# A Mamba-2 block with a quantised FFN on one core: the decay rows of a head pair are loaded in that pair's own turn of the DMA queue

## The chip, the cores and the metric

One NeuronCore of a Trainium2 chip runs the whole program. The metric is the device time of one execution in microseconds (us), taken as the median of several executions. The engines are named as the profile names them: PE is TensorE (PEld its weight loads), DVE is VectorE, ACT is ScalarE, POOL is GpSimd and SP is SyncE, which here issues every DMA.

## The reference, cut to what matters

The input is 1024 tokens of 512 channels. After a layer norm the result is the sum of the input, a Mamba-2 mixer and a linear layer with quantised weights.

```python
zxbcdt = xn @ in_proj_w.T                      # gate z, x, B, C, dt
xBC = silu(causal_conv(xBC, 4 taps) + conv_b)
dt = softplus(dt + dt_bias);  A = -exp(A_log)
L = exp(segment_sum(A * dt))                   # decays inside a chunk
Y_diag = (C @ B.T * L) @ (x * dt)              # per head and chunk
states = B.T @ (decay_states * x * dt)         # carried over the chunks
Y_off = C @ states * exp(A_cumsum)
y = (Y_diag + Y_off + D * x) * silu(z)
out = x_in + group_rms_norm(y) * norm_w @ out_proj_w.T + ffn(xn)
```

There are 128 heads of 64 channels in 8 groups; B and C are shared by the 16 heads of a group. The kernel uses chunks of 128 tokens, so there are 8 chunks.

## The kernel before, in words

The work is tiled by **pairs** of heads: 64 pairs, 8 to a group. Each engine has its own program: a loop over 8 groups, in it a loop over the pairs (unrolled by two for the double buffers), and after the pairs of a group a tail that projects the next group's B and C and multiplies the group's gated output by its slice of the output weights. The engines are kept in step by semaphores written by hand. Fp32 products are made of three passes (high times high, high times low, low times high), so each weight tile is split into `w_hi` by ACT (L402, `split_hi`) and `w_lo` by POOL (L309, `split_lo`) before PE may use it.

In the turn of pair q the engines do this, each in its own order:

- **SP** loads the weights of the next pair's x into `w_raw1` and of this pair's gate z into `w_raw0` (L187, `load_w`, which waits until the tile before was split), the convolution parameters (L193), the per-pair vector `vec` (L257), the output weights `wo_raw` (L262), the rows `yoff` (L266, waiting at L264 until POOL has added the pair before), and then waits at L269 until ACT has made both heads' exponentials of pair q before it loads the decay rows of pair q+1 into `rows` (L236, `load_rows`, four DMAs).
- **ACT** makes the exponentials of head 0 from `rows` into `em` (L513, `decays(0)`), the first convolution tap of the next pair's x (L406), `decays(1)`, the second half's first tap, then `split_hi(1)`, the scaled output weights (L534), the SiLU of the gate's first half (L539), the SiLU of the next pair's x (L412), the gate's second half, `split_hi(0)`.
- **DVE** adds the result of the pair before (L778), scales x (L734), multiplies the exponentials of head 0 with the scores (L743, `scores(0)`), adds the convolution taps of one half (L614), carries the states over the chunks (L751, L759), `scores(1)`, the taps of the other half, and small work for the outputs (L768, L773).
- **POOL** does `split_lo(1)`, `split_lo(0)`, then for the pair adds `yoff` (L372), gates (L375), squares (L381) and sums the squares (L385).
- **PE** transposes x (L935), which waits for the SiLU of L412; projects the next pair's x (L831, 24 matmuls), the new states (L947), half of the gate (L831, 12), the states times C (L960), which waits for DVE's carried states; the other half of the gate (12), and the products inside the chunks (L971).

`rows` and `em` are two buffers: `em` holds the exponentials, and `rows` is free for the next pair as soon as both `decays` of this pair are done. The semaphore `e_ready` counts finished `decays`. The semaphore values called START (2) are offsets, added once at the beginning.

Of the kernel before, what the change touches and what calls it, by code (L numbers as in the profile page):

```python
# [27 lines left out]
PAIRS = INNER // P  # L28
# [7 lines left out]
SUB = 4  # L36
SP_ROWS = CH // SUB
INV_W = HID * HID // QUANT_GROUP // P
START = 2
# [3 lines left out]
def mamba_ffn_kernel(nc, x, w_in, conv_par, dt_bias, a_log, d_pairs, norm_w, w_out, w_ffn, b_ffn, q_scale, q_zp, out):  # L43
    with ExitStack() as ctx:
# [3 lines left out]
        def sem(name):  # L48
            return ctx.enter_context(nc.semaphore(name))
# [82 lines left out]
        rows_in = sem("rows_in")  # L132
# [17 lines left out]
        e_ready, yoff_in = sem("e_ready"), sem("yoff_in")  # L150
# [16 lines left out]
        def slot_no(g, p):  # L167
            return g * (PPG + 1) + p + 2

        def conv_no(g, p):  # L170
            return g * (PPG + 2) + p + 3
# [3 lines left out]
        @block.sync  # L175
        def _(sp):
            sp.dma_start(inv_raw[:, :], q_scale.rearrange("g (a o) -> (g a) o", o=INV_W)).then_inc(scale_in, 16)
            x_tiles = x.rearrange("(i p) k -> p i k", p=P)
            for i in range(0, 8, 4):
                sp.dma_start(acc[:, i:i + 4, :], x_tiles[:, i:i + 4, :]).then_inc(x_in[i // 4], 16)  # L180

            def load_w(slot, row, after=None):

                if after is not None:
                    sp.wait_ge(hi_ready[slot], after)
                    sp.wait_ge(lo_ready[slot], after)
                sp.dma_start(w_raw[slot][:, :], w_in[bass.ds(row * P, P), :]).then_inc(raw_in[slot], 16)  # L187

            def load_cpar(slot, row, after=None):

                if after is not None:
                    sp.wait_ge(conv_done, after)
                sp.dma_start(cpar[slot][:, :], conv_par[bass.ds(row * P, P), :]).then_inc(cpar_in[slot], 16)  # L193

            load_w(0, DT0)
            load_w(1, X0)
            sp.dma_start(dtb[:, 0:1], dt_bias).then_inc(par_in, 16)
            sp.dma_start(dtb[:, 1:2], a_log).then_inc(par_in, 16)
            for h in range(2):
                sp.dma_start(dpar[h * 64:h * 64 + 64, 0, :], d_pairs[h:h + 1, :].to_broadcast([64, PAIRS])).then_inc(par_in, 16)  # L200
            sp.dma_start(dpar[:, 1, :], norm_w).then_inc(par_in, 16)
            load_cpar(0, 0)
            load_cpar(1, PAIRS)
            sp.dma_start(wo_raw[:, :], b_ffn.to_broadcast([P, HID])).then_inc(bias_in, 16)

            sp.wait_ge(inv_ready, 1)
            sp.dma_start(inv_d.rearrange("g (a o) -> (g a) o", o=INV_W), inv_raw[:, :]).then_inc(inv_out, 16)
            sp.wait_ge(inv_out, 16)

            def load_ffn(kt):  # L210
                w, s, z, inv = ffn_st[kt]
                sp.dma_start(w, w_ffn[kt * P:(kt + 1) * P, :]).then_inc(ffn_in[kt], 16)

                groups = slice(kt * (P // QUANT_GROUP), (kt + 1) * (P // QUANT_GROUP))
                for dst, src in ((inv, inv_d), (z, q_zp), (s, q_scale)):
                    sp.dma_start(dst, src[groups, :].unsqueeze(1).to_broadcast([P // QUANT_GROUP, QUANT_GROUP, HID])).then_inc(ffn_in[kt], 16)

            load_ffn(0)
            load_ffn(1)
            load_w(0, B0, 1)  # L220
            load_w(1, C0, 1)
            load_ffn(2)
            load_ffn(3)
            load_cpar(0, PAIRS + GROUPS, 1)

            sp.wait_ge(dt_step, 16)
            parts = em[:, 1, :].rearrange("p (c b i) -> p c b i", b=SUB, i=SP_ROWS)
            for b in range(SUB):
                sp.dma_start(acs_d[b], parts[:, :, b, :]).then_inc(scratch_out, 16)

            def load_rows(q):

                for b in range(SUB):
                    src = acs_d[b:, bass.ds(q * 2, 2), :, :].rearrange("b h c i -> b (h c i)")
                    dst = rows[b * SP_ROWS:(b + 1) * SP_ROWS, b:, :, :, :].rearrange("p b h c i -> p b (h c i)")
                    sp.dma_start(dst, src.unsqueeze(0).to_broadcast([SP_ROWS, SUB - b, 2 * SEQ // SUB])).then_inc(rows_in, 16)  # L236

            sp.wait_ge(dt_act, 4 + NCH + 2)
            sp.dma_start(ecs_d, zs[:, :]).then_inc(scratch_out, 16)

            sp.wait_ge(vec_kept, 6)
            sp.dma_start(vec_d, tt).then_inc(scratch_out, 16)

            sp.wait_ge(scratch_out, 16 * (SUB + 2))
            sp.wait_ge(mask_step, 6)
            load_rows(0)
            with sp.Fori(0, GROUPS) as g:
                with sp.Fori(0, PPG // 2) as pp:
                    for par in range(2):
                        q = g * PPG + pp * 2 + par  # L250
                        p = pp * 2 + par
                        load_w(1, q + X0 + 1, slot_no(g, p))
                        load_w(0, q + Z0, slot_no(g, p))
                        load_cpar((1 + par) % 2, (q + 1), conv_no(g, p) - 1)

                        sp.wait_ge(res_added, START + q)
                        sp.dma_start(vec[par][:, :], vec_d[:, bass.ds(q * VEC, VEC)]).then_inc(vec_in[par], 16)  # L257

                        sp.wait_ge(bias_added, 8)
                        sp.wait_ge(wo_hi_ready, START + q)  # L260
                        sp.wait_ge(wo_lo_ready, START + q)
                        sp.dma_start(wo_raw[:, :], w_out[bass.ds(q * P, P), :]).then_inc(wo_in, 16)  # L262

                        sp.wait_ge(y_summed, START + q)  # L264
                        for h in range(2):
                            sp.dma_start(yoff[h * HEAD_DIM:(h + 1) * HEAD_DIM, CH:],  # L266
                                         ecs_d[bass.ds(q * 2 + h, 1), CH:].to_broadcast([HEAD_DIM, SEQ - CH])).then_inc(yoff_in, 16)

                        sp.wait_ge(e_ready, q * 2 + 2)  # L269
                        load_rows((q + 1) % PAIRS)  # L270

                gn = (g + 1) % GROUPS
                load_w(1, gn + C0, slot_no(g, PPG))
                load_cpar(1, gn + PAIRS, conv_no(g, PPG) - 1)
                load_w(0, gn + B0, slot_no(g, PPG))
                load_cpar(0, gn + PAIRS + GROUPS, conv_no(g, PPG))
            load_w(1, X0, slot_no(GROUPS, 0))
            load_w(0, Z0, slot_no(GROUPS, 0))
            for i in range(8):
                sp.wait_ge(tile_added, START + 8 * (GROUPS - 1) + i + 1)  # L280
                sp.dma_start(out.rearrange("(i p) o -> p i o", p=P)[:, i, :], acc[:, i, :]).then_inc(out_done, 16)
            sp.wait_ge(rows_in, 16 * SUB * (PAIRS + 1))
            sp.wait_ge(out_done, 8 * 16)

        @block.gpsimd
# [104 lines left out]
        def _(act):  # L390
            eng = nc.scalar
            nc.scalar.sem_inc(z_ready, START)
            nc.scalar.sem_inc(y_hi_ready, START)
            nc.scalar.sem_inc(wo_hi_ready, START)

# [100 lines left out]
            with act.Fori(0, GROUPS) as g:  # L496
                with act.Fori(0, PPG // 2) as pp:
                    for par in range(2):
                        q = g * PPG + pp * 2 + par
# [83 lines left out]
        def _(dve):  # L583
# [135 lines left out]
            with dve.Fori(0, GROUPS) as g:  # L719
                with dve.Fori(0, PPG // 2) as pp:  # L720
                    for par in range(2):
                        q = g * PPG + pp * 2 + par
# [16 lines left out]
                        def scores(h):  # L739

                            dve.wait_ge(g_kept, g * 2 + 2)
                            dve.wait_ge(e_ready, q * 2 + h + 1)
                            eng.scalar_tensor_tensor(out=em[:, h, :], in0=em[:, h, :], scalar=1.0, in1=g_T[:, :],  # L743
                                                     op0=ALU.min, op1=ALU.mult).then_inc(m_ready, 1)

                        scores(0)
                        taps_of(x_next, fa, 0, cp, conv_no(g, p))

# [3 lines left out]
                        for c in range(1, NCH - 1):  # L752
                            if c == CPB:
                                dve.wait_ge(states_ready, q * 2 + 2)
                            for h in range(2):
# [5 lines left out]
                                                         in1=fn[:, c * CH + h * HEAD_DIM:c * CH + (h + 1) * HEAD_DIM],  # L761
                                                         op0=ALU.mult, op1=ALU.add).then_inc(s_step, 1)
                        scores(1)
                        taps_of(x_next, fa, 1, cp, conv_no(g, p))

# [277 lines left out]
```

## Time and profile before

| | us |
|---|---|
| median of 3 executions (1818.69 to 1824.08) | 1819.3 |
| the profiled execution, its own time | 1822.26 |
| its span, first to last instruction | 1820.5 |
| PE busy | 1670.6 (92%) |
| DVE busy | 1380.0 (76%) |
| ACT busy | 994.2 (55%) |
| POOL busy | 850.7 (47%) |

The span is what the views of the profile divide up; 1.76 us of the execution's own time lie outside it. Busy times are sums over stages with different limits: the eight stages of pairs are the larger part of the span, the tails of the groups and the start are the rest.

### The profile page before, as it was taken

The page shows a single profiled execution, that of the slowest core. Times are in us where ns is not written, and L with a number is a line of the kernel's source. Part 1 is how long each engine was busy: PE and PEld are TensorE (multiplying, and loading weights), DVE is VectorE, ACT ScalarE, POOL GpSimd, SP SyncE. Part 2 cuts the span into 40 slices and gives each one's busy share as a digit, 9 for nine tenths or more (in the row PEclk, how much of TensorE's full clock was granted, in tenths as well). Part 3 has the DMA queues.
Part 4 walks back from the last instruction along what each step waited for, and adds up shares of the span by engine and source line. Part 5 has one row for each costly group of instructions (what it writes and reads, how often), then busy time and mean ns, then how long its engine had stood idle before and what let it go on. Part 6 is the DMA issues. An engine that isn't in the chain of part 4 may idle for free.

```text
span 1820.5 us, 33667 instructions
## 1 busy us (share of the span) xinstructions
PE 1670.6 (92%) x9952; PEld 1407.6 (77%) x9952; DVE 1380.0 (76%) x2261; ACT 994.2 (55%) x2002; POOL 850.7 (47%) x510
## 2 busy tenths in 40 slices
PE   3699899999899989999899999999999989999999
PEld 3487778777787778878788777877778778877877
DVE  4878885788848887588956888489875898578884
ACT  3545663566536565376634665366743766357652
POOL 2816561266604655066622566046640665225660
PEclk9799999999999999999999999999999999999999
DMA  5144330233203332033312332023320343023321
GB/s 156 37 126 104 100 96 18 69 91 103 72 17 85 105 98 64 27 91 99 107 28 57 101 92 86 17 83 114 91 64 27 91 119 87 28 69 91 96 79 46
DMA packets 97038, 142.63 MB, mean 78 GB/s; under 512 B 36161, under 2 KB 36161, under 8 KB 96897
## 3 DMA queue, kind: packets, MB, share of 16 engines
q1 hardware_dynamic: 97024, 142.48, 27.8%
q8 instruction: 6, 0.10, 0.0%
q14 instruction: 8, 0.06, 0.0%
HBM read 137.09 MB, written 5.34 MB: 78 GB/s over the span
## 4 chain that ended last, share of the span: by engine, by line
PE 46%; ACT 18%; issue 12%; DVE 9%; DMA 8%; SPq 5%; ACTq 1%; POOL 0%; DVEq 0%; POOLq 0%
PE ps L1004 19%; PE ps L831 14%; ACT em L513 8%; DMA w_raw<-w_in_dram 7%; PE ps L960 4%; PE ps L971 3%; DVE st L759 3%; SPq L236 3%; DVE xT L614 2%; ACT L504 2%; PE ps L935 2%; ACT L539 2%; ACT xT L412 1%; PE ps L885 1%; ACT wo_hi L534 1%
## 5 line engine op out<-in xcount | busy, mean ns | idle before, releaser
L309 POOL TENSOR_TENSOR w_lo<-w_raw,w_hi 128x512 fp32r<-128x512 f32 x150 | 195.8, 1308 | 833.6 <-ACT w_hi L402 774.3
L831 PE MATMUL ps<-xn_hi,w_hi 128*128 128x512 f32 x1184 | 490.5, 414 | 20.0 <-POOL w_lo L309 19.6
L831 PE MATMUL ps<-xn_lo,w_hi 128*128 128x512 f32 x1184 | 468.0, 395 | 0.0
L831 PE MATMUL ps<-xn_hi,w_lo 128*128 128x512 f32 x1184 | 467.5, 395 | 0.0
L402 ACT ACTIVATE w_hi<-w_raw 128x512 fp32r<-128x512 f32 x150 | 93.5, 629 | 404.7 <-DMA w_raw<-w_in_dram 404.7
L513 ACT ACTIVATE em<-rows,vec 128x128 f32<-128x128 f32 x1024 | 312.1, 389 | 0.0
L743 DVE SCALAR_TENSOR_TENSOR em<-em,g_T 128x1024 f32<-128x1024 f32 x128 | 264.0, 2062 | 46.5 <-ACT em L513 46.5
L614 DVE SCALAR_TENSOR_TENSOR xT<-ps,cpar,xT 128x512 f32<-128x512 f32 (+3 forms) x390 | 291.3, 747 | 9.4 <-ACT xT L406 0.2
L831 PEld LDWEIGHTS ps<-xn_hi,w_hi 128*128 128x128 f32 x1184 | 228.5, 193 | 63.4 <-issue 22.2
L831 PEld LDWEIGHTS ps<-xn_hi,w_lo 128*128 128x128 f32 x1184 | 226.1, 191 | 51.4
L831 PEld LDWEIGHTS ps<-xn_lo,w_hi 128*128 128x128 f32 x1184 | 228.4, 193 | 41.3
L790 DVE TENSOR_TENSOR y_lo<-ys,y_hi 128x512 fp32r<-128x512 f32 x128 | 100.1, 786 | 168.1 <-ACT y_hi L553 166.4
L1004 PE MATMUL ps<-wo_hi,y_hi 128*128 128x512 f32 x512 | 202.5, 396 | 3.4 <-DVE y_lo L790 3.4
L553 ACT ACTIVATE y_hi<-ys 128x512 fp32r<-128x512 f32 x128 | 79.3, 629 | 223.7 <-PE ps L1004 220.9
L1004 PE MATMUL ps<-wo_hi,y_lo 128*128 128x512 f32 x512 | 199.5, 390 | 0.0
L1004 PE MATMUL ps<-wo_lo,y_hi 128*128 128x512 f32 x512 | 199.4, 389 | 0.0
L960 PE MATMUL ps<-c_T,st 128*128 128x128 f32 x896 | 131.5, 306 | 70.7 <-DVE st L759 70.7
L960 PEld LDWEIGHTS ps<-c_T,st 128*128 128x128 f32 x896 | 122.8, 215 | 88.2 <-DVE st L759 85.9
L375 POOL TENSOR_TENSOR ys<-ys,zs 128x1024 f32 x64 | 169.0, 2640 | 17.1 <-POOL ys L372 17.1
L381 POOL TENSOR_TENSOR ysq<-ys 128x512 f32 x128 | 155.5, 1234 | 14.3 <-POOL ys L375 14.3
L385 POOL TENSOR_TENSOR sqs<-sqs,ysq 128x1024 f32<-128x1024 f32 x64 | 152.6, 2385 | 7.9 <-POOL ysq L381 5.4
L759 DVE SCALAR_TENSOR_TENSOR st<-st,vec,ps 128x64 f32<-128x64 f32 x768 | 152.9, 275 | 2.3
(144 smaller groups left out, 2406.5 us busy)
## 6 DMA issues: line engine op xcount, KB each, us to landing
w_raw<-w_in_dram SPq DMA_DIRECT2D x150, 256.0 KB, 3.6
yoff<-exp_cumsum SPq DMA_DIRECT2D x128, 224.0 KB, 3.5
rows<-cumsum_rows SPq DMA_DIRECT2D x65, 256.0 KB, 3.6
wo_raw<-w_out_dram SPq DMA_DIRECT2D x64, 256.0 KB, 2.6
rows<-cumsum_rows SPq DMA_DIRECT2D x65, 192.0 KB, 3.8
rows<-cumsum_rows SPq DMA_DIRECT2D x65, 128.0 KB, 3.6
rows<-cumsum_rows SPq DMA_DIRECT2D x65, 64.0 KB, 3.7
pair_vectors<-ys SPq DMA_DIRECT2D x1, 2112.0 KB, 7.7
```

What stands on the lines that cost most here:

```text
L309: eng.tensor_tensor(w_lo[slot][:, :], w_raw[slot][:, :], w_hi[slot][:, :].bitcast(F32), ALU.subtract).then_inc(lo_ready[slot], 1)
L375: eng.tensor_tensor(y, y, zs[:, :], ALU.mult).then_inc(y_gated, 1)
L381: ins = eng.tensor_tensor(ysq[:, half * HALF:(half + 1) * HALF], yh, yh, ALU.mult)
L385: eng.tensor_tensor(sqs[:, :], sqs[:, :], ysq[:, :], ALU.add).then_inc(sq_added, 1)
L513: ins = eng.activation(em[:, h, cs].rearrange("p (b i) -> p b i", b=SUB), rows[:, :, h, c, :], ACT.Exp, bias=v[:, NEG_ACS + 2 * c + h:NEG_ ...
L614: eng.scalar_tensor_tensor(out=dst[:, lo:hi], in0=src[:, lo - k:hi - k], scalar=cp[:, TAPS - 1 - k:TAPS - k], in1=dst[:, lo:hi], op0=ALU.m ...
L743: eng.scalar_tensor_tensor(out=em[:, h, :], in0=em[:, h, :], scalar=1.0, in1=g_T[:, :], op0=ALU.min, op1=ALU.mult).then_inc(m_ready, 1)
L759: eng.scalar_tensor_tensor(out=st[:, c, hs], in0=st[:, c - 1, hs], scalar=v[:, DEC + 2 * c + h:DEC + 2 * c + h + 1], in1=fn[:, c * CH + h ...
L790: eng.tensor_tensor(y_lo[half][:, :, :], src, y_hi[half][:, :, :].bitcast(F32), ALU.subtract).then_inc(y_lo_ready, 1)
L831: ins = eng.matmul(dst[:, h, :], w[slot][:, kt * P:(kt + 1) * P], a[:, kt, h * HALF:(h + 1) * HALF], start=(kt == 0 and n == 0), stop=(kt ...
L960: ins = eng.matmul(fn[:, c * CH:(c + 1) * CH], st[:, c - 1, :], c_T[:, c * CH:(c + 1) * CH], start=True, stop=True)
L1004: ins = eng.matmul(ps_a[:, i % 2, :], a[half][:, k, :], w[:, ws], start=(n == 0), stop=(n == 23))
```

## The change

The load of the rows of pair q moves from the end of the turn of pair q-1 to the turn of pair q, behind the loads of the weights, the convolution parameters and `vec`, and with it goes the wait for the exponentials of pair q-1. The first load, ahead of the loops, goes away, since the first turn now does it; the last turn no longer loads rows that nobody uses, and the wait for those at the end goes as well. `e_ready` gets the offset START, so that the first turn's wait passes.

```diff
             sp.wait_ge(mask_step, 6)
-            load_rows(0)
             with sp.Fori(0, GROUPS) as g:
...
                         sp.dma_start(vec[par][:, :], vec_d[:, bass.ds(q * VEC, VEC)]).then_inc(vec_in[par], 16)
 
+                        sp.wait_ge(e_ready, START + q * 2)
+                        load_rows(q)
+
                         sp.wait_ge(bias_added, 8)
...
-
-                        sp.wait_ge(e_ready, q * 2 + 2)
-                        load_rows((q + 1) % PAIRS)
...
-            sp.wait_ge(rows_in, 16 * SUB * (PAIRS + 1))
             sp.wait_ge(out_done, 8 * 16)
...
             nc.scalar.sem_inc(z_ready, START)
+            nc.scalar.sem_inc(e_ready, START)
...
-                            dve.wait_ge(e_ready, q * 2 + h + 1)
+                            dve.wait_ge(e_ready, START + q * 2 + h + 1)
```

## Rows read from the trace of the kernel before

**Rows 1.** Waits of the engines: line and releaser, us in total, times, longest.

```profile
ACT w_hi L402 <- DMA w_raw<-w_in_dram: 404.7, 69, 8.8
PE ps L960 <- DVE st L759: 70.7, 36, 2.1
PE ps L935 <- ACT xT L412: 25.7, 29, 2.3
...
SPq L236 <- ACT em L513: 455.7, 64, 48.9
```

**Rows 2.** SP's DMA issues in one turn: start us, us, line, transfer, count.

```profile
1649.13 1.19 SPq L266 DMA_DIRECT2D yoff<-exp_cumsum  x2
1652.39 1.87 SPq L236 DMA_DIRECT2D rows<-cumsum_rows  x4
1654.67 0.94 SPq L187 DMA_DIRECT2D w_raw<-w_in_dram  x2
```

**Rows 3.** ACT's timeline in the same turn, with idle time before and releaser.

```profile
1658.46 0.63 ACT L402 ACTIVATE w_hi<-w_raw 128x512 fp32r<-128x512 f32 x1 [5.59 <-DMA w_raw<-w_in_dram]
...
1661.51 1.05 ACT L412 ACTIVATE xT<-xT 128x1024 f32<-128x1024 f32 x1
...
1662.93 0.63 ACT L402 ACTIVATE w_hi<-w_raw 128x512 fp32r<-128x512 f32 x1
...
1664.98 2.44 ACT L513 ACTIVATE em<-rows,vec 128x128 f32<-128x128 f32 x8
```

**Rows 4.** PE's timeline: two pairs in a row, and a later long pair.

```profile
1645.05 1.09 PE L935 MATMUL ps<-ident,xT 128*128 128x128 f32 x8
...
1662.71 1.09 PE L935 MATMUL ps<-ident,xT 128*128 128x128 f32 x8 [0.57 <-ACT xT L412]
...
1675.71 1.83 PE L960 MATMUL ps<-c_T,st 128*128 128x128 f32 x14 [2.11 <-DVE st L759]
...
1682.12 1.09 PE L935 MATMUL ps<-ident,xT 128*128 128x128 f32 x8
...
1712.76 3.21 PE L960 MATMUL ps<-c_T,st 128*128 128x128 f32 x14 [2.11 <-DVE st L759]
```

**Rows 5.** DVE's timeline in the same two pairs: scores of both heads, taps.

```profile
1648.88 1.22 DVE L743 SCALAR_TENSOR_TENSOR em<-em,g_T 128x1024 f32<-128x1024 f32 x1
...
1655.24 2.88 DVE L743 SCALAR_TENSOR_TENSOR em<-em,g_T 128x1024 f32<-128x1024 f32 x1
1658.04 2.31 DVE L614 SCALAR_TENSOR_TENSOR xT<-ps,cpar,xT 128x512 f32<-128x512 f32 x3
...
1667.53 3.28 DVE L743 SCALAR_TENSOR_TENSOR em<-em,g_T 128x1024 f32<-128x1024 f32 x1 [1.38 <-ACT em L513]
...
1675.58 1.22 DVE L743 SCALAR_TENSOR_TENSOR em<-em,g_T 128x1024 f32<-128x1024 f32 x1
```

**Rows 6.** POOL's timeline in the same two pairs.

```profile
1646.78 2.14 POOL L372 TENSOR_TENSOR ys<-ys,yoff 128x896 f32 x1 [1.01 <-DVE ys L778]
1649.18 3.17 POOL L375 TENSOR_TENSOR ys<-ys,zs 128x1024 f32 x1 [0.27 <-POOL ys L372]
...
1663.69 1.29 POOL L309 TENSOR_TENSOR w_lo<-w_raw,w_hi 128x512 fp32r<-128x512 f32 x1 [3.08 <-ACT w_hi L402]
1664.95 2.12 POOL L372 TENSOR_TENSOR ys<-ys,yoff 128x896 f32 x1
...
1672.88 2.36 POOL L385 TENSOR_TENSOR sqs<-sqs,ysq 128x1024 f32<-128x1024 f32 x1 [0.17 <-POOL ysq L381]
```

**Rows 7.** Windows: one stretch with engines, clock, DMA; the eight pair stages' sum.

```profile
1713.00:1716.40 3.40, 3.40 (x16) 3.30 (x16) 3.33 (x5) 2.60 (x4) 1.27 (x1) 0.50 0.17 47
...
sum 1227.83, PE 1131.39; mean PE 141.42
```

**Rows 8.** Start of the program: POOL's eight adds, and a DVE multiply beside them.

```profile
72.49 11.18 POOL L355 TENSOR_TENSOR acc<-acc,wo_raw 128x512 f32<-128x512 f32 x8
...
81.10 1.44 DVE L702 TENSOR_TENSOR xw<-xs,sqs 128x1024 f32<-128x1024 f32 x1
```

## The prediction

> **What bounds the kernel now.** I read the view of waits first, because a load that is moved can only help where somebody waits for it. ACT waits 404.7 us in 69 places for a weight load to split it, and the DMA queue waits 455.7 us in 64 places, once per pair, for the exponentials [rows 1]. That is the order of SP at work: the weights of the next turn stand behind the wait for this pair's exponentials. But PE is busy for 92% of the span, and PE's own waits are small: 70.7 us in 36 places for the states of DVE, and 25.7 us in 29 places for the SiLU of the next x [rows 1]. So most of ACT's 404.7 us is hidden, and the gain must be looked for in PE's two waits and in what follows from them.
>
> Next come the timelines of one turn, SP, ACT, PE, DVE and POOL beside each other. PE's show that there are two kinds of pairs. A **short** one begins at 1645.05, has no wait for states, and the next begins at 1662.71, after a wait of 0.57 us for the SiLU [rows 4]. Without that wait it would have begun at 1662.14 or a little before; I take a period of 17.05 us. A **long** one begins at 1662.71, waits 2.11 us for the states and lasts 19.41 us [rows 4]. The 36 waits for states say that 36 of the 64 pairs are long and 28 short [rows 1].
>
> What makes a pair long is a race between DVE and POOL. In the short pair DVE starts the scores of head 0 at 1648.88, 3.83 us into the pair, and needs 1.22 us; POOL's gating, which starts 0.30 us later, is the one that stretches (3.17 us) [rows 5, 6]. In the long pair the exponentials come late: the scores start 4.82 us into the pair, behind POOL's gating, and take 3.28 us [rows 5]. The two operations do not share; the later one waits for the earlier one to end. The states, and PE's wait, follow from there. The Trainium skill states the same as a rule (SBUF — State Buffer, section "Who interferes with whom"): a VectorE instruction with two inputs in SBUF contends with a GpSimd instruction that reads SBUF, and whichever issues first has the port for its whole length.
>
> The late exponentials come from ACT's order. The weights are split at 1658.46 after a wait of 5.59 us for their DMA, so the SiLU comes at 1661.51, `split_hi(0)` at 1662.93 and the next exponentials at 1664.98 [rows 3], 2.27 us into the next pair.
>
> Some long pairs cost more. In one PE idles 2.11 us for the states, and then 14 small matmuls take 3.21 us instead of 1.83 [rows 4]. The granted clock of the stretch behind it is 0.50, that is 1.2 GHz [rows 7]. Such a pair is about 1.6 us longer: 1.4 us in these matmuls and the rest in the projection behind them.
>
> **The change, part by part.**
>
> *Weights earlier.* Now the weights are issued at 1654.67 behind the rows at 1652.39; after the change they come right behind `yoff`, whose two issues end at 1650.32 [rows 2]. That is 4.3 us earlier. The split started 3.79 us after the issue [rows 2, 3], so it could run at about 1654.1, 9.1 us into the pair. This removes nearly all of ACT's wait. All waits in front of the weights (both splits of the tile before, the SiLU and the DVE addition of the turn before) have passed by then.
>
> *Rows, and the moved wait.* The rows' wait for the exponentials ends at about 1652.3 as before [rows 2]; the issues put in front of it are two weights (0.94 us), and one each of parameters and vector. From 1650.35 these end at about 1652.2 with the gaps seen now. So the rows go out at the same time or some 0.2 us later. They are needed by the next exponentials at 1664.98 [rows 3], over 10 us after their issue, so I take nothing. Behind the moved wait stand `wo_raw`, which must wait for DVE's work at the end of the pair anyway, and `yoff`, which waits for POOL in the next pair; neither moves. At a group's end the rows now also wait for the SiLUs of B and C in the tail; a tail is some 60 us long and its rows are needed after it: nothing. The first load moves behind four issues, once, at most some 2 us.
>
> *Wait at the end, last load, offset.* Four DMAs in the last turn go away, ahead of the last tail, which covers them; the offset is a constant. Nothing, from either side.
>
> *What the earlier split gives.* In a **short** pair the taps end at 1660.35, 15.30 us in [rows 5]. The SiLU, which now waits for ACT, would start at about 15.36 instead of 16.46 and end at 16.41, before PE is ready at 17.05. The wait of 0.57 us disappears: period 17.05. `split_hi(0)` follows the SiLU by 1.42 us [rows 3], so at 16.78, and the exponentials 2.05 us later, at 18.83; the scores started 2.55 us after those [rows 3, 5], at 21.38, which is 4.33 in the next pair. POOL splits 0.76 us after `split_hi(0)` and starts `yoff` 1.26 us after that [rows 3, 6], at 18.80, or 1.75 in the next pair. Its gating comes 2.40 us behind [rows 6], at 4.15. So POOL wins by 0.18 us, and a short pair is still followed by a long one. From `yoff` on POOL to the states on PE are 10.76 us, and from there to the next pair 6.41 [rows 4, 6]: the long pair's period becomes 1.75 + 10.76 + 6.41 = 18.92; I take 19.0.
>
> In that **long** pair POOL's sum of squares ends 10.29 us after `yoff` began [rows 6], at 12.04. The next x weights are ready, so POOL splits them at once, until about 13.35, just where the scores of head 1 want to start (1675.58, 10.63 after `yoff` [rows 5, 6], so 12.38). They end at about 14.5, about 0.9 us later than now, the taps at 16.7, and `split_hi(0)` comes at about 18.2, 0.8 before the next pair. The exponentials start 1.25 into it, the scores at 3.83 and POOL's gating at 4.13 (as in the short pair, [rows 5, 6]). DVE wins by 0.3: short. By the Trainium skill's rule (SBUF — State Buffer, same section) this is where the change costs something: the split issues first and the scores wait for its whole length. The trace agrees with the rule (1.22 us against 3.28 [rows 5]).
>
> A group's first pair has no POOL work beside it, ACT is ahead after it, and its successor is short too. A group would then have 5 short and 3 long pairs: 5 × 17.05 + 3 × 19.0 = 142.3 us. For the half clock I add 1.6 us to one long pair in two, 2.4 us, since PE's wait for the states would be some 1.7 us instead of 2.1 (PE is free 10.89 us into the long pair [rows 4], the states come 12.5 to 12.6 us into it) and I cannot say whether that is short enough; the ends are 0 and 4.8. That is 144.7 us a group, 1157.6 for eight, against 1227.8 now [rows 7]: a gain of 70 us (50 with the half clock in all, 89 in none). The tails, bound by PE, I leave as they are. The profiled execution spans 1820.5 and took 1822.3; 70 less is 1752, and the median is 3 below the profiled execution: **1750 us**.
>
> **The rivals.**
>
> *Every pair from the third on is long.* The margin of 0.3 us behind a long pair is lost if the scores of head 1 or the taps come later than worked out. Then a group has 2 × 17.05 + 6 × 19.0 = 148.1: 43 us less, about 1776. For it: the margin is small. Against: today a pair with 2.11 us of waiting is followed by one beginning 19.41 later without any wait [rows 4].
>
> *Only PE's wait for the SiLU goes.* The long pairs stay as many and as long as they are, since POOL's order sets them, and 25.7 us [rows 1] are the whole gain: about 1794. For it: PE is 92% busy and DVE's chain is untouched. Against: exponentials and POOL's first steps both hang on `split_hi(0)`, which moves.
>
> *No long pairs at all.* If DVE wins the race by the 0.18 us that I have it lose, all 64 are short: 64 × 17.05 = 1091, 137 less, about 1682. The sum of small latencies can turn it, but a short pair after a short pair is not in the rows.
>
> *Slower, by POOL's earlier split.* In a short pair the scores of head 1 wait behind the sum of squares already (2.88 us [rows 5]). With the weights early, the split stands right behind that sum. If POOL keeps DVE out from one instruction to the next, the scores wait 1.28 us more, the taps end at 16.6 and the SiLU delays PE by 0.7 us: short 17.8. The next pair's POOL work starts about 0.6 later than worked out above, long 19.55, with waits over 2 us and the half clock in half of them or all: 32 × (17.8 + 19.55 + 0.8 to 1.6) = 1221 to 1246, so 1812 to 1838. It decides when the scores end 1.1 us later than now, at 14.2 in a short pair. Against it: at the start a DVE multiply of 1024 elements took 1.44 us in the middle of POOL's eight adds that follow each other in 11.18 us [rows 8], so DVE gets a turn between two instructions of POOL.
>
> *The change does not do it:* the weights still come late. The issue of `yoff` ends 2.1 us before that of the rows begins [rows 2]; this I exclude.
>
> **How the numbers follow.** The forecast case has 0.48, every pair long 0.15, only the SiLU's wait 0.15, no long pairs 0.07, POOL's split 0.15. What a measurement can tell from no change is about 0.3%, 5.5 us. The first four are all faster, 0.85; the last is divided: same 0.07, slower 0.08. The forecast case's own range is 1733 to 1772. The range of 8 in 10 takes in 1776 and 1794 and some way towards no long pairs: 1715 to 1797.
>
> **What would show it.** After the change ACT's wait for weight loads should fall from 404.7 us to under 100, and `w_hi` for x should start about 9 us into a pair; PE's wait for the SiLU (25.7) should go to nearly zero; the waits for states should fall from 36 to about 24 and each to 1.7 us; POOL's first split should stand right behind its sum of squares. If the scores of head 1 take over 3.5 us in short pairs, the last rival holds; if the number of waits for states stays at 36, the SiLU rival. The prediction is wrong if the pairs' order differs: it rests on two margins of 0.2 and 0.3 us.

## The result, and the profile after

The changed kernel takes 1770.6 us (median of 4, 1770.08 to 1771.72) against 1820.1 for the kernel before (median of 4): the ratio is 0.9726, interval 0.9709 to 0.9742. That is 49.5 us less, where 70 were forecast. The profiled execution took 1771.72 us, with a span of 1770.0.

The waits are read first again: line and releaser, us in total, times, longest.

```profile
ACT xT L411 <- DVE xT L613: 181.4, 64, 3.9
ACT w_hi L401 <- DMA w_raw<-w_in_dram: 114.6, 60, 8.0
PE ps L959 <- DVE st L758: 44.8, 24, 1.9
PE ps L830 <- DVE yoff L772: 3.5, 8, 0.4
...
SPq L236 <- ACT em L512: 317.4, 8, 44.3
```

ACT's wait for weights fell from 404.7 us to 114.6 (the forecast was under 100), PE's wait of 25.7 us for the SiLU is gone, and the waits for states fell from 36 to 24 [rows 1]. ACT now waits for DVE's taps in every pair: the SiLU is held up by DVE and no longer by a weight load. SP's wait for the exponentials remains in 8 places, once per group, during the tail, where nothing is queued behind it that anybody needs yet.

A short pair and the long pair behind it, on SP (the long pair's turn only), ACT and PE of the changed kernel: start us, us, line, transfer or operation, count, idle time before and releaser.

```profile
1598.17 1.19 SPq L268 DMA_DIRECT2D yoff<-exp_cumsum  x2
1599.77 0.93 SPq L187 DMA_DIRECT2D w_raw<-w_in_dram  x2
...
1602.20 1.86 SPq L236 DMA_DIRECT2D rows<-cumsum_rows  x4
```

```profile
1586.10 0.63 ACT L401 ACTIVATE w_hi<-w_raw 128x512 fp32r<-128x512 f32 x1 [1.60 <-DMA w_raw<-w_in_dram]
...
1592.42 1.06 ACT L411 ACTIVATE xT<-xT 128x1024 f32<-128x1024 f32 x1 [2.79 <-DVE xT L613]
...
1593.86 0.62 ACT L401 ACTIVATE w_hi<-w_raw 128x512 fp32r<-128x512 f32 x1
...
1595.90 2.44 ACT L512 ACTIVATE em<-rows,vec 128x128 f32<-128x128 f32 x8
```

```profile
1576.74 1.09 PE L934 MATMUL ps<-ident,xT 128*128 128x128 f32 x8
...
1593.88 1.09 PE L934 MATMUL ps<-ident,xT 128*128 128x128 f32 x8
...
1606.66 2.68 PE L959 MATMUL ps<-c_T,st 128*128 128x128 f32 x14 [1.88 <-DVE st L758]
...
1614.69 1.09 PE L934 MATMUL ps<-ident,xT 128*128 128x128 f32 x8
```

The weights go out right behind `yoff`, ahead of the rows; before, it was the other way round [rows 2]. `w_hi` starts 9.36 us into the pair instead of 13.41 [rows 3]. The next transposes follow without a wait, after 17.14 us [rows 4]. The long pair behind still waits 1.88 us for states, and its 14 small matmuls take 2.68 us: this one has a stretch at half clock and lasts 20.81 us. The granted clock behind the wait (stretch and its length, PE busy, granted clock with 1.00 for 2.4 GHz, DMA share, GB/s) is 0.51, which is 1.2 GHz:

```profile
1607.50:1610.90 3.40, 3.40 (x14) 0.51 0.01 2
```

The race between DVE and POOL in the same two pairs, DVE first, then POOL:

```profile
1580.74 1.22 DVE L742 SCALAR_TENSOR_TENSOR em<-em,g_T 128x1024 f32<-128x1024 f32 x1
...
1587.07 3.08 DVE L742 SCALAR_TENSOR_TENSOR em<-em,g_T 128x1024 f32<-128x1024 f32 x1
1590.07 2.31 DVE L613 SCALAR_TENSOR_TENSOR xT<-ps,cpar,xT 128x512 f32<-128x512 f32 x3
...
1598.37 3.38 DVE L742 SCALAR_TENSOR_TENSOR em<-em,g_T 128x1024 f32<-128x1024 f32 x1 [0.68 <-ACT em L512]
...
1606.52 1.90 DVE L742 SCALAR_TENSOR_TENSOR em<-em,g_T 128x1024 f32<-128x1024 f32 x1
```

```profile
1581.03 3.19 POOL L373 TENSOR_TENSOR ys<-ys,zs 128x1024 f32 x1 [0.27 <-POOL ys L370]
...
1586.69 2.38 POOL L383 TENSOR_TENSOR sqs<-sqs,ysq 128x1024 f32<-128x1024 f32 x1 [0.17 <-POOL ysq L379]
1589.03 2.27 POOL L307 TENSOR_TENSOR w_lo<-w_raw,w_hi 128x512 fp32r<-128x512 f32 x1
...
1595.86 2.13 POOL L370 TENSOR_TENSOR ys<-ys,yoff 128x896 f32 x1
1598.26 2.41 POOL L373 TENSOR_TENSOR ys<-ys,zs 128x1024 f32 x1 [0.27 <-POOL ys L370]
...
1603.73 2.38 POOL L383 TENSOR_TENSOR sqs<-sqs,ysq 128x1024 f32<-128x1024 f32 x1
1606.06 1.28 POOL L307 TENSOR_TENSOR w_lo<-w_raw,w_hi 128x512 fp32r<-128x512 f32 x1
```

In the short pair DVE's scores start 0.29 us ahead of POOL's gating, take 1.22 us, and the gating stretches to 3.19. In the long pair the gating starts 0.11 us ahead of the scores, and they take 3.38 us. At the pairs' other end POOL's split of the next weights now stands right behind its sum of squares, as forecast: in the short pair the scores of head 1 are queued behind the sum, come before the split and take 3.08 us with the waiting, and the split stretches to 2.27 us; in the long pair the split is first and the scores take 1.90 us instead of 1.22 [rows 5].

The pair stages of three of the eight groups and their sum over all eight, in the same columns.

```profile
111.10:255.73 144.63, 138.96 (x929) 0.99 0.39 99
...
1351.45:1499.27 147.82, 142.20 (x929) 0.97 0.34 92
1559.79:1706.04 146.25, 140.56 (x929) 0.98 0.35 93
sum 1171.29, PE 1125.83; mean PE 140.73
```

The stages together fell from 1227.8 us [rows 7] to 1171.3, that is by 56.5; the span fell by 50.5, so the tails and the start gave 6.0 back.

The gain is not spread evenly. Before, the stages of the first three groups took 155.4 to 158.0 us and the other five 151.4 to 151.9; the first of each kind:

```profile
111.36:267.66 156.30, 141.42 (x930) 0.98 0.35 95
759.69:911.60 151.91, 140.82 (x930) 0.98 0.35 97
```

After the change the first three take 144.6 us each and the others 146.25 to 147.8. So 36 of the 56.5 us come from three groups. In these the weights of x were split 14.3 to 16.0 us into all pairs but one, where the rows shown before, from the last group, have 13.41. Why the loads came later there is not shown.

### The profile page after: what moved, and what is told of

The parts are those of the page before. It is cut to its first block, busy times and chain, and to the rows that moved or that the text cites. A ratio compares the mean times of both kernels' runs of the same rounds, so it can differ in the third digit from the quotient of the medians.

```text
span 1770.0 us, 33663 instructions
## 1 busy us (share of the span) xinstructions
PE 1666.0 (94%) x9952; PEld 1405.2 (79%) x9952; DVE 1382.3 (78%) x2261; ACT 1002.7 (57%) x2002; POOL 883.5 (50%) x510
## 4 chain that ended last, share of the span: by engine, by line
PE 58%; DVE 23%; issue 9%; ACT 7%; SPq 1%; DMA 1%; ACTq 1%; DVEq 0%; POOL 0%; POOLq 0%
PE ps L830 22%; PE ps L1003 20%; DVE st L758 6%; DVE xT L613 6%; DVE em L742 6%; PE ps L959 4%; PE ps L970 3%; ACT em L512 3%; PE ps L946 2%; PE ps L934 2%; ACT L503 2%; PE ps L884 1%; DVE y_lo L789 1%; DVE st L750 1%; PE ps L849 1%
## 5 line engine op out<-in xcount | busy, mean ns | idle before, releaser
L307 POOL TENSOR_TENSOR w_lo<-w_raw,w_hi 128x512 fp32r<-128x512 f32 x150 | 228.6, 1527 | 737.7 <-ACT w_hi L401 716.8
L742 DVE SCALAR_TENSOR_TENSOR em<-em,g_T 128x1024 f32<-128x1024 f32 x128 | 282.8, 2209 | 16.1 <-ACT em L512 16.1
L789 DVE TENSOR_TENSOR y_lo<-ys,y_hi 128x512 fp32r<-128x512 f32 x128 | 105.3, 828 | 166.9 <-ACT y_hi L552 166.9
L373 POOL TENSOR_TENSOR ys<-ys,zs 128x1024 f32 x64 | 178.6, 2791 | 17.1 <-POOL ys L370 17.1
L411 ACT ACTIVATE xT<-xT 128x1024 f32<-128x1024 f32 x65 | 68.9, 1061 | 181.5 <-DVE xT L613 181.4
L401 ACT ACTIVATE w_hi<-w_raw 128x512 fp32r<-128x512 f32 x150 | 93.1, 626 | 114.8 <-DMA w_raw<-w_in_dram 114.6
L379 POOL TENSOR_TENSOR ysq<-ys 128x512 f32 x128 | 148.7, 1182 | 14.3 <-POOL ys L373 14.3
```

The costliest lines, as they stand in the source:

```text
L307: eng.tensor_tensor(w_lo[slot][:, :], w_raw[slot][:, :], w_hi[slot][:, :].bitcast(F32), ALU.subtract).then_inc(lo_ready[slot], 1)
L373: eng.tensor_tensor(y, y, zs[:, :], ALU.mult).then_inc(y_gated, 1)
L379: ins = eng.tensor_tensor(ysq[:, half * HALF:(half + 1) * HALF], yh, yh, ALU.mult)
L789: eng.tensor_tensor(y_lo[half][:, :, :], src, y_hi[half][:, :, :].bitcast(F32), ALU.subtract).then_inc(y_lo_ready, 1)
```

## The experiments

All edits but one are made on the changed kernel. "Before" is the kernel before, run beside each.

**The weights late again.** The rows stay in their own turn, but ahead of both weight loads.

```diff
+                        sp.wait_ge(e_ready, START + q * 2)
+                        load_rows(q)
                         load_w(1, q + X0 + 1, slot_no(g, p))
                         load_w(0, q + Z0, slot_no(g, p))
...
-                        sp.wait_ge(e_ready, START + q * 2)
-                        load_rows(q)
```

> Rows in the pair's own turn, but with their wait ahead of both weight loads, so the weights are as late as before the change. Theory (the gain is the earlier weights): all of it goes, 1820 us within 8, ACT's wait for weight loads back at about 400 us, 36 waits of PE for states. Rival (the gain is from the rows: one load less, no wait at the end, another place between the transfers): it stays near 1771.

1819.1 us, ratio to before 1.0006 (0.9988 to 1.0024). The waits of this kernel:

```profile
ACT w_hi L400 <- DMA w_raw<-w_in_dram: 362.5, 68, 8.6
PE ps L958 <- DVE st L757: 69.1, 35, 2.1
PE ps L933 <- ACT xT L410: 26.5, 30, 2.0
```

The whole gain is gone and the waits of before are back. The one load less, the missing wait at the end and the offset are worth nothing that can be measured.

**Only the x weights early.** The rows between the two weight loads.

```diff
                         load_w(1, q + X0 + 1, slot_no(g, p))
+                        sp.wait_ge(e_ready, START + q * 2)
+                        load_rows(q)
                         load_w(0, q + Z0, slot_no(g, p))
...
-                        sp.wait_ge(e_ready, START + q * 2)
-                        load_rows(q)
```

> The x weights ahead of the wait and the rows, the gate's weights behind them. Theory (ACT waits for the x weights in the middle of a pair; the gate's weights are needed only at its end, 7 us later): 1771 us within 8, the pair pattern as after the change. Rival (the gate's weights and their split start the next pair's race, so they must be early too): 1790 to 1820.

1775.5 us, ratio 0.9785 (0.9749 to 0.982). PE waits for states 24 times, 44.9 us in all, as after the change. By the two ratios to the kernel before, the x weights carry most of the gain, 2.15% of 2.74%, and the rest looks like half clock. The pairs last as long as in the changed kernel where no half clock falls (17.1 and 19.2 us), the profiled execution has 19 half-clock stretches instead of 17, and the four runs go from 1769.5 to 1782.0 us as their granted clock goes from 0.975 to 0.968. No cost of the late gate weights themselves is seen.

**DVE's taps ahead of its second scores.**

```diff
-                        scores(1)
                         taps_of(x_next, fa, 1, cp, conv_no(g, p))
+                        scores(1)
```

> The changed kernel, with DVE's last taps ahead of the scores of head 1, so that the SiLU and behind it the next exponentials come earlier after a short pair. Theory (a short pair is followed by a long one only because ACT's next exponentials lose a race against POOL's gating): every pair becomes short, no wait of PE for states, no half clock: 64 pairs of 17.1 us, 1094 against 1171 us, so about 1694 us. Rival (DVE is simply full, 17.4 us of work in a pair, and the order only moves the wait to another place): 1760 to 1775.

1686.4 us, ratio 0.9291 (0.9274 to 0.9307): 84 us below the 1770.6 of the changed kernel, or 79 by the two ratios, as the kernel before took 1815.3 beside this run and 1820.1 beside the changed kernel. PE waits for states nowhere, and about 27 us of the gain are the 17 half-clock stretches that go with the waits. DVE and then PE in a pair of this kernel, and the pair stage of its group in the columns of the windows above:

```profile
754.29 1.21 DVE L742 SCALAR_TENSOR_TENSOR em<-em,g_T 128x1024 f32<-128x1024 f32 x1
...
760.61 2.31 DVE L613 SCALAR_TENSOR_TENSOR xT<-ps,cpar,xT 128x512 f32<-128x512 f32 x3
762.84 2.10 DVE L742 SCALAR_TENSOR_TENSOR em<-em,g_T 128x1024 f32<-128x1024 f32 x1
```

```profile
750.29 1.09 PE L934 MATMUL ps<-ident,xT 128*128 128x128 f32 x8
761.04 1.73 PE L959 MATMUL ps<-c_T,st 128*128 128x128 f32 x14
...
767.32 0.87 PE L934 MATMUL ps<-ident,xT 128*128 128x128 f32 x6
```

```profile
699.29:835.50 136.21, 136.21 (x930) 1.00 0.36 100
```

Every pair is short, about 17.03 us from transposes to transposes, PE is busy for the whole of the stage, and the clock is full (1.00). The taps end early enough that the SiLU, `split_hi(0)` and the next exponentials win the race in every pair. The second scores are late now, but PE needs them last. DVE was not full (121.95 of this stage's 136.21 us are busy): only its order was against it.

**The same order of DVE, with the weights late**, in the kernel before the change; the diff is the same.

> The same order of DVE in the kernel before the change. Theory (there the SiLU waits on ACT behind the late weights, so earlier taps give nothing): 1820 us within 10. Rival (DVE's order alone makes the pairs short, late weights or not): below 1760.

1816.3 us, ratio 1.0011 (0.9997 to 1.0026): nothing. ACT still waits for the weights and PE for the states:

```profile
ACT w_hi L402 <- DMA w_raw<-w_in_dram: 400.1, 68, 7.8
PE ps L960 <- DVE st L759: 68.0, 33, 2.1
```

So the change was worth more than its own 49.5 us: without it the better order of DVE gives nothing, with it another 79 to 84.

**More work for POOL.** In every pair one more subtraction ahead of the `yoff` addition, whose result nobody uses.

```diff
+                        pool.wait_ge(xn_lo_ready, 8)
+                        pool.wait_ge(sq_added, START + q)
+                        eng.tensor_tensor(ysq[:, :HALF], xn_hi[:, 0, :HALF].bitcast(F32), xn_lo[:, 0, :HALF].bitcast(F32),
+                                          ALU.subtract).then_inc(extra, 1)
                         pool.wait_ge(res_added, START + q + 2)
...
+                        pool.wait_ge(extra, q + 1)
                         for half in (1, 0):
```

> The changed kernel with more work: POOL does one more subtraction of 128x512 (about 1.3 us, its result is used by nobody) in every pair, ahead of the yoff addition, 64 in all. Theory (a pair is long because POOL's gating starts 0.1 us ahead of DVE's scores of head 0): POOL now comes 1.3 us later, DVE wins the race, the pairs become short: 1685 to 1720 us, waits of PE for states gone, scores of head 0 at 1.22 us. Rival (POOL and DVE get in each other's way in proportion to their work): 1771 or more, up to 64 x 1.3 = 82 us more.

1703.1 us, ratio 0.9358 (0.9317 to 0.9398): 67 us below the changed kernel, with 83 us more work on POOL. POOL and DVE of this kernel in the first pair after two short ones:

```profile
1139.42 1.31 POOL L371 TENSOR_TENSOR ysq<-xn_hi,xn_lo 128x512 f32<-128x512 f32 x1
1140.67 2.15 POOL L375 TENSOR_TENSOR ys<-ys,yoff 128x896 f32 x1
1143.08 3.05 POOL L378 TENSOR_TENSOR ys<-ys,zs 128x1024 f32 x1 [0.27 <-POOL ys L375]
```

```profile
1141.94 1.96 DVE L748 SCALAR_TENSOR_TENSOR em<-em,g_T 128x1024 f32<-128x1024 f32 x1 [0.66 <-ACT em L518]
```

The scores now meet the `yoff` addition and not the gating, get their turn between the two, and end after 1.96 us instead of 3.38. They were expected to take 1.22 and the waits for states to be gone; 32 waits are left, but of 0.7 us at most, 14.5 us in all. The pairs last 17.0 to 18.0 us and none 19.17. That the order of arrival sets the pairs is shown: work was only added, and later gating made them shorter.

**A shorter wait for the states.** 3 of the gate's last 12 matmuls run ahead of PE's wait.

```diff
+                        project(ps_t, 0, slot_no(g, p), (1,), (0,))
                         pe.wait_ge(s_step, q * 13 + 13)
...
-                        project(ps_t, 0, slot_no(g, p), (1,))
+                        project(ps_t, 0, slot_no(g, p), (1,), range(1, KT))
```

> The changed kernel, with 3 of the 12 matmuls of the gate's second half moved ahead of PE's wait for the states, so that the wait shrinks by 0.68 us to about 1.2 us and the order of everything else stays. Theory (the half clock follows these waits): no stretch at 1.2 GHz is left in the pair stages, granted clock 0.99 there, and long pairs are at most 18.5 us; 1729 us if the pairs keep their order, 1762 us if long pairs now follow each other (the next exponentials then lose the race by 0.1 us). Rival (the half clock has nothing to do with the length of this wait): clock 0.97 in the later groups as now, 1755 to 1771 us.

1733.6 us (1722.79 to 1733.68), ratio 0.9525 (0.9483 to 0.9566). In the profiled execution, which took 1722.8, PE waits for states 19 times, 1.2 us at most. The pair stages of two of its groups, and a long pair in the second:

```profile
712.33:850.11 137.78, 136.56 (x929) 1.00 0.36 98
1113.23:1254.73 141.50, 137.28 (x929) 1.00 0.34 96
```

```profile
1147.31 1.09 PE L934 MATMUL ps<-ident,xT 128*128 128x128 f32 x8
1160.08 1.83 PE L960 MATMUL ps<-c_T,st 128*128 128x128 f32 x14 [1.20 <-DVE st L758]
1165.82 1.09 PE L934 MATMUL ps<-ident,xT 128*128 128x128 f32 x8
```

The clock is full (1.00) in the stages of all eight groups, the long pair lasts 18.51 us, and in five groups the pairs keep their order. In the other three, of which the first line is one, only short pairs followed after the first or second long one: 19 long pairs in all instead of 24, which was not expected. The other four runs took 1732.7 to 1733.7 us. Five more long pairs, at 18.5 + 17.4 us for two pairs instead of 2 × 17.03, would add 9.2 us to the profiled 1722.8 and make it 1732, so I take it that in these all groups keep the order; they were not profiled. Of the two times that the theory gave, 1729 us is the nearer. None of the 19 waits of 1.2 us is followed by half clock here; of the 24 waits of 1.84 to 1.89 in the changed kernel 17 are.

**No wait for the states at all.** All 12 of the gate's last matmuls run ahead.

```diff
+                        project(ps_t, 0, slot_no(g, p), (1,))
                         pe.wait_ge(s_step, q * 13 + 13)
...
-                        project(ps_t, 0, slot_no(g, p), (1,))
```

> The changed kernel, with all 12 matmuls of the gate's second half ahead of the states' product, so PE waits for states nowhere. Theory (behind PE, the loop of POOL's gating, DVE's scores, taps and ACT's SiLU takes 18.5 us in a long pair): PE's wait moves to the SiLU, all pairs from the third on are long, 8 x (2 x 17.1 + 6 x 18.5) = 1162 against 1171 us, so about 1760 us. Rival (PE's wait for the states is what makes pairs long): all short, 1694 us.

1754.0 us, ratio 0.9636 (0.9594 to 0.9678). PE's wait comes back at the SiLU, and from the third on the pairs last 18.05 and 18.64 us in turn:

```profile
PE ps L934 <- ACT xT L411: 47.8, 40, 1.6
```

The wait for states is not what makes a pair long, but only where it shows; this is slower than moving 3 matmuls.

## Why the prediction was right, and where its sums were off

**The weights, not the rows.** Right, and shown from both sides: with the rows in the new turn but the weights late, nothing is gained; with only the x weights early, most of it is. The rows and their moved wait cost nothing, as forecast, though the rows go out later than worked out: 8.73 us into the short pair instead of 7.34 [rows 2, 4], 1.4 us later and not 0.2. ACT waits for rows only once, 5.4 us for the first ones, and the first pair begins no later than before (111.10 and 111.36 us).

**Short and long pairs.** Right in its order: a group now has 5 short and 3 long pairs, 24 long ones in all where there were 36, and the waits for states number 24. The two narrow margins fell to the sides worked out: a short pair is followed by a long one, since the gating starts 0.11 us ahead (0.18 was worked out), and a long one by a short one. The taps experiment and the one with more POOL work turn the first margin, and the time follows. Scores and gating, in the short and in the long pair, all started 0.16 to 0.23 us later than worked out, as much as the margins themselves; the margins held because the two of a race were late together, which is luck in part.

The count of long pairs before was right, but the lengths read from the last group hold for the later groups alone: in the first three, pairs without a wait for states lasted 18.5 to 19.4 us except the last, since the SiLU came late there. The forecast took only the measured sum of 1227.8 us from them, so this did not hurt it.

The Trainium skill's rule (SBUF — State Buffer, section "Who interferes with whom") is that a VectorE instruction with two SBUF inputs and a GpSimd instruction that reads SBUF exclude each other and that the order of issue decides; the runs agree, 3.38 us against 1.22 for the same scores.

**The half clock, mis-sized.** I took it in half of the long pairs, with waits of 1.7 us, which came out as 1.84 to 1.89. Without it a group's stage is 16.95 + 4 × 17.12 + 3 × 19.17 = 142.9 us, worked out from the transposes of the trace; the stages measured are 144.6 three times, 147.8 four times and 146.25 once, which is one, three and two half-clock stretches of about 1.6 us: 17 in 24 long pairs instead of 12. This is 8 us of the miss. That waits of 1.2 us get none was shown. The length of the wait is not all: in the kernel before, 34 waits of 1.79 to 2.14 us had 16 such stretches, a smaller share although most of these waits were longer. Which waits get one was not settled.

**The long pair, mis-sized.** 19.17 us instead of 19.0, 4 us in all. The working had `split_hi(0)` 0.27 us before the long pair begins; it comes 0.02 before it, since the short pair itself is later: its first scores start 4.00 us after the transposes, not 3.83, and its second scores meet a later sum of squares. The 3.83 was read from a pair in the first half of the unrolled loop; after the change the short pairs behind a long one stand in the second half, and the three short pairs that stood there in the kernel before started at 3.99 to 4.00 as well. The short pairs, 17.12 instead of 17.05, and the first of each group make 1.4 more.

**The tails, left out.** I left them as they were. They and the start give back 6.0 us. One part is in the waits: PE now waits 8 times for DVE's `yoff` product, 3.5 us in all, when it begins to project C. I read it so: a group now ends with a short pair, and DVE's work of that pair is not done when PE's is. The short end alone is not enough for it: the taps kernel also ends its groups with short pairs, has no such wait, and its tails take 60.1 us as most did before, where the changed kernel's take 60.5. The other 2.5 us are not accounted for.

These terms make 8 + 4 + 1.4 + 6 = 19.4 us, against 20.6 between 1750 and 1770.6; the rest is that the median lies 1.1 us below the profiled execution and not 2 to 3. All of them went the same way, so the result lies at the slow end of the forecast case's own range (1733 to 1772).

**The rivals.** The time alone would not have told the forecast from its nearest rival, every pair long from the third on, at 1776; the count of waits does. That only the wait for the SiLU goes is out: the number of long pairs fell. That all pairs from the third are long is out in the changed kernel (24 waits, not 48), and so is the one that no pair is long, which two small edits then reached or nearly reached. The slower rival, POOL's earlier split, is out: in short pairs the scores of head 1 take 3.08 us, not over 3.5, and DVE gets its turn between two instructions of POOL that follow each other without a gap. In long pairs the split does cost the scores 0.7 us, which PE does not wait for.

## What to carry to other kernels

A load that others need early must not stand in an in-order queue behind a wait that belongs to a later need; look at what is queued behind each wait. When two engines exclude each other on an operation, the order in which they arrive can set the whole stage, so a gain upstream shows only once it turns such a race: work out who arrives first, to a tenth of a microsecond. The taps order is a version that beats both kernels, 0.9291 of before, and it needs the early weights to do so.

## What the runs showed of the hardware

More work can be faster: 83 us of added POOL work took 67 us off, because it made POOL's gating come behind DVE's scores. PE at 1.2 GHz for a stretch followed 17 of 24 waits of 1.84 to 1.89 us in an otherwise busy stage, 16 of 34 waits of 1.79 to 2.14 us in the kernel before, and none of 19 waits of 1.2 us. The first scores of a short pair start 4.00 or 3.83 us after the transposes, in turn, in the kernel where all pairs are short; why the two halves of the unrolled loop differ by 0.17 us was not tried.
